# Attention and modulated layer on one core: layer products moved between the score rounds, V products behind Q

**Profiler page.** One profiled execution on the slowest core, in us unless ns is written; L12 is line 12 of the kernel. 1 busy time (PEld: TensorE's weight loads), 2 busy tenths in 40 slices (PEclk: granted clock), 3 DMA queues, 4 the chain that ended last, 5 costly groups with the idle time before them and its releaser, 6 DMA issues.

```text
span 2225.0 us, 60738 instructions
## 1 busy us (share of the span) xinstructions
PE 2201.1 (99%) x22636; PEld 1974.8 (89%) x22636; DVE 1893.7 (85%) x6738; ACT 1283.8 (58%) x5404; POOL 1059.7 (48%) x849
## 2 busy tenths in 40 slices
PE   7999999999999999999999999999999999999998
PEld 7898898988989988989889899889898998898887
DVE  6888888888888888888888888888888888888886
ACT  6465565565664655655656646556556466465563
POOL 3454544544534545445445345454354453554543
PEclk9999999999999999999999999999999999999999
DMA  5766666666667667566666676675666766766653
GB/s 210 208 181 189 200 177 195 202 186 195 189 180 204 182 187 203 176 195 202 186 195 191 178 207 179 189 202 174 195 201 184 198 189 180 204 181 187 202 168 95
DMA packets 165815, 419.71 MB, mean 189 GB/s; under 512 B 15632, under 2 KB 32784, under 8 KB 149008
## 3 DMA queue, kind: packets, MB, share of 16 engines
q1 hardware_dynamic: 165520, 415.83, 64.3%
HBM read 249.83 MB, written 165.94 MB: 187 GB/s over the span
## 4 chain that ended last, share of the span: by engine, by line
PE 94%; DVE 2%; DMA 2%; issue 1%; SPq 0%; POOL 0%; ACT 0%; POOLq 0%; DVEq 0%
PE B L876 16%; PE A L833 11%; PE B L835 11%; PE B L833 11%; PE B L834 11%; PE A L835 10%; PE A L834 10%; PE att L900 9%; PE att L916 5%; DMA p_blocks<-pB 1%; DMA pT<-p_blocks 1%; DVE S L615 0%; DVE S L625 0%; DVE pB L643 0%; DMA S<-in_wqkv 0%
## 5 line engine op out<-in xcount | busy, mean ns | idle before, releaser
L448 ACT ACTIVATE S<-S,nmax 128x129 f32<-128x129 f32 x2048 | 795.7, 405 | 792.0 <-DVE nmax L632 792.0
L365 POOL TENSOR_TENSOR S<-S,rz 128x512 f32<-128x512 f32 x512 | 555.5, 1110 | 1098.3 <-DVE rz L636 1098.3
L625 DVE CUSTOM_DVE_ANT_0 S<-S,maskb 128x129 f32<-128x129 f32 x2048 | 453.4, 287 | 18.6
L448 ACT ACTIVATION_READ_ACCUMULATOR S<-S,nmax 128x1 f32 x2048 | 415.0, 203 | 0.0
L615 DVE TENSOR_TENSOR S<-att,causal_scale 128x1032 f32<-128x1032 f32 (+2 forms) x256 | 308.8, 1226 | 13.2 <-PE att L900 5.9
L833 PE MATMUL A<-xT_hi,w_hi 128*128 128x256 f32 x1024 | 293.3, 286 | 0.3 <-DVE w_lo L574 0.2
L643 DVE STREAM_TRANSPOSE pB<-S 128x2048 f32<-128x2048 f32 x126 | 289.9, 2301 | 2.0 <-POOL S L365 2.0
L833 PE MATMUL B<-xT_hi,w_hi 128*128 128x256 f32 x1024 | 286.2, 280 | 2.3 <-DVE v L601 2.3
L835 PE MATMUL B<-xT_hi,w_lo 128*128 128x256 f32 x1024 | 286.4, 280 | 0.0
L834 PE MATMUL A<-xT_lo,w_hi 128*128 128x256 f32 x1024 | 286.0, 279 | 0.0
L835 PE MATMUL A<-xT_hi,w_lo 128*128 128x256 f32 x1024 | 285.9, 279 | 0.0
(11 more groups left out here) (102 smaller groups left out, 5274.4 us busy)
## 6 DMA issues: line engine op xcount, KB each, us to landing
p_blocks<-pB SPq DMA_DIRECT2D x126, 1024.0 KB, 4.9
pT<-p_blocks SPq DMA_DIRECT2D x504, 256.0 KB, 5.2
xT<-in_xt SPq DMA_DIRECT2D x64, 512.0 KB, 4.9
xin<-in_x SPq DMA_DIRECT2D x64, 512.0 KB, 6.1
vrow<-v_rows SPq DMA_DIRECT2D x64, 512.0 KB, 4.0
out<-xb SPq DMA_DIRECT2D x63, 512.0 KB, 6.7
maskb<-in_mask SPq DMA_DIRECT2D x64, 128.0 KB, 6.8
S<-in_wqkv SPq DMA_DIRECT2D x4, 512.0 KB, 8.0
```

Of the source, the lines that this page charges most:

```text
L365: nc.gpsimd.tensor_tensor(s, s, rz[:, b, heads].unsqueeze(2).to_broadcast([P, HC, P]), ALU.mult).then_inc(norm_done, 1)
L448: last = nc.scalar.activation(S[b][:, h, :], S[b][:, h, :], ACT.Exp, bias=nmax[:, b, h:h + 1], accum_out=zsum[:, b, h:h + 1])
L625: last = nc.vector.tensor_tensor_reduce(out=S[b][:, h, :], in0=S[b][:, h, :], in1=maskb[:, p.slot, b, :], scale=1.0, scalar=LOWEST, op0=AL ...
```

**Timings so far.**

| | before |
|---|---|
| median of 3 runs | 2226.29 us (2226.19 to 2226.69) |
| profiled execution | 2226.85 us, span 2225.0 us |
| granted TensorE clock, mean | 0.996 |
| TensorE matmuls busy | 2201.1 us, 99% |
| VectorE busy | 1893.7 us, 85% |
| ScalarE busy | 1283.8 us, 58% |
| GpSimd busy | 1059.7 us, 48% |
| chain that ended last | PE 94%, DVE 2%, DMA 2%, issue 1% |

**Task.**

```python
qkv = x @ c_attn_w + c_attn_b
q, k_word, v_word = split(qkv, 3)
k = concat([cond @ uk_w.T + uk_b, k_word]); v = concat([cond @ uv_w.T + uv_b, v_word])
scores = einsum("bhqd,bhkd->bhqk", q, k) / sqrt(32)
scores = where(kj <= qi + 1, scores, -10000.0) + mask
out = softmax(scores) @ v            # 128 x 129 per head
x = x + out @ c_proj_w + c_proj_b
# layer: Efou = x, y = cond
w = scale * weight * y[:, None, :]
w = w * rsqrt(sum(w * w, axis=2) + 1e-8)
x = x + einsum("boi,bil->bol", w, x.reshape(b, in_f, tokens))
```

**Modification.** In the steps from pair 2 on, the layer runs one step later, on pair p-2, into `B`: one half (24 matmuls) behind the first score round, the other half behind the second, followed by the first half of K. The third round is followed at once by the attention output of p-1, then the second half of K, the projection out, Q, and all of V of pair p. K goes to `A` bank 0 and `att` bank 3, Q to `att` banks 1 and 2, the attention output to the second banks of `A` and `B`, V to `A`. VectorE demodulates p-2 in one piece behind batch 0's maxima; all of batch 1's maxima stand behind the third round, ahead of the low part of the attention output. The V copies come last in its step. GpSimd normalizes batch 1 in one piece, and the load of V's row waits at another place in the DMA queue. Steps 0 and 1 have forms of their own; the last step keeps its order.

```diff
+        def k_columns(c):
+            return columns(A, c) if c < 2 else att[:, 3, 256 * (c - 2):256 * (c - 2) + 256]
+
+        def q_columns(c):
+            return columns(att[:, 1:3], c)
+
+        def av_bank(p, b):
+            if p.k >= PAIRS - 2:
+                return att[:, b, :]
+            return B[:, 1, :] if b else A[:, 1, :]
+
+        def v_bank(p, b):
+            return (A if 1 < p.k < PAIRS - 1 else B)[:, b, :]
 
...
-                    sp.wait_ge(v_kept, p.count(2, 2))
-                    load_vrow(p.at(1))
...
+                sp.wait_ge(v_kept, p.count(2, 2))
+                load_vrow(p.at(1))
                 take_p(p, 1)
...
                 normalize(p, 0, range(NC))
                 if back:
                     scale_y(p.at(-1), 0)
-                if ahead:
-                    normalize(p, 1, range(0, 1))
-                if back and ahead:
-                    scale_y(p.at(-1), 1)
-                normalize(p, 1, range(1 if ahead else 0, NC))
-                if not ahead:
+                normalize(p, 1, range(NC))
+                if back:
                     scale_y(p.at(-1), 1)
                 if ahead:
                     floor_mask(p.at(1))
...
                 if not back:
                     act.wait_ge(dn_step, 1)
                     nc.scalar.activation(dn_r, dn_u, ACT.Sqrt).then_inc(dn_root, 1)
-                if back:
-                    keep_yx_hi(p.at(-1), 1)
                 if ahead:
                     keep_q_hi(p.at(1), 0)
                     keep_q_hi(p.at(1), 1)
+                if back:
+                    keep_yx_hi(p.at(-1), 1)
 
...
-            def keep_k_lo(p):
+            def keep_k_lo(p, halves=range(NC)):
 
                 dve.wait_ge(khi_done, p.count(1, 1))
-                for c in range(NC):
-                    nc.vector.scalar_tensor_tensor(
-                        out=k_lo[:, c, :, 0:P], in0=columns(A, c).rearrange("p (b t) -> p b t", b=2),
+                for c in halves:
+                    last = nc.vector.scalar_tensor_tensor(
+                        out=k_lo[:, c, :, 0:P], in0=k_columns(c).rearrange("p (b t) -> p b t", b=2),
                         scalar=kbias[:, c:c + 1], in1=k_hi[:, c, :, 0:P].bitcast(F32), op0=ALU.add, op1=ALU.subtract)
+                    if c == 1:
+                        last.then_inc(klo_half, 1)
+                if halves[-1] < NC - 1:
+                    return
...
-                nc.vector.tensor_tensor(v[:, p.slot, b, :], B[:, b, :], vrow[:, b, :], ALU.add).then_inc(v_kept, 1)
+                nc.vector.tensor_tensor(v[:, p.slot, b, :], v_bank(p, b), vrow[:, b, :], ALU.add).then_inc(v_kept, 1)
...
             def step(p, back, ahead):
                 if not back:
                     return first_step(p)
+                if not ahead:
+                    keep_scores(p, 0)
+                    row_max(p, 0, 0, 6)
+                    keep_scores(p, 1)
+                    row_max(p, 0, 6, H)
+                    keep_scores(p, 2)
+                    row_max(p, 1, 0, H)
+                    return last_step(p)
                 keep_scores(p, 0)
                 row_max(p, 0, 0, 6)
                 keep_scores(p, 1)
                 row_max(p, 0, 6, H)
+                if p.k == 2:
+                    dve.wait_ge(dn_newton, 4)
+                if p.k > 1:
+                    demodulate(p.at(-2), B)
+                else:
+                    keep_v(p, 0)
+                    keep_v(p, 1)
                 keep_scores(p, 2)
                 row_max(p, 1, 0, H)
-                if not ahead:
-                    return last_step(p)
-                keep_v(p, 0)
-                if back:
-                    keep_aT_lo(p.at(-1), 0)
+                keep_aT_lo(p.at(-1), 0)
                 invert_sum(p, 0)
-                if back:
+                keep_aT_lo(p.at(-1), 1)
+                first_residual(p.at(-1), 0)
+                transpose_blocks(p, 0)
+                first_residual(p.at(-1), 1)
+                invert_sum(p, 1)
+                keep_k_lo(p.at(1))
+                keep_q_lo(p.at(1), 0)
+                transpose_blocks(p, 1)
+                keep_q_lo(p.at(1), 1)
+                keep_yx_lo(p.at(-1), 0)
+                keep_yx_lo(p.at(-1), 1)
+                if p.k > 1:
+                    keep_v(p, 0)
                     keep_v(p, 1)
-                    keep_aT_lo(p.at(-1), 1)
-                    first_residual(p.at(-1), 0)
-                transpose_blocks(p, 0)
-                if back:
-                    first_residual(p.at(-1), 1)
-                invert_sum(p, 1)
-                if back:
-                    keep_yx_lo(p.at(-1), 0)
-                if ahead:
-                    keep_k_lo(p.at(1))
-                if back:
-                    keep_yx_lo(p.at(-1), 1)
-                if ahead:
-                    keep_q_lo(p.at(1), 0)
-                    keep_q_lo(p.at(1), 1)
-                transpose_blocks(p, 1)
-                if p.k == 1:
-                    dve.wait_ge(dn_newton, 4)
-                if p.at(1).k < LAST.k:
-                    demodulate(p.at(-1), A)
 
...
-                if p.k > 2:
-                    pe.wait_ge(out_done, p.at(-3).count(2, 2))
+                if p.k > 1:
+                    pe.wait_ge(v_kept, p.at(-2).count(2, 2))
...
             def project_q(p, back):
                 for c in range(NC):
-                    if p.k > 1 and c % 2 == 0:
-                        pe.wait_ge(x1_done, p.at(-2).count(2, c // 2 + 1))
+                    if p.k == 1 and c == 0:
+                        pe.wait_ge(dn_step, 1)
                     w = slice(P * c, P * c + P)
-                    last = three_products(columns(B, c), [((w_hi[:, n, w], w_lo[:, n, w]), x_moving(p, n))
+                    last = three_products(q_columns(c), [((w_hi[:, n, w], w_lo[:, n, w]), x_moving(p, n))
                                                           for n in range(NC)])
                     if c % 2:
                         last.then_inc(q_done, 1)
@@ -869,40 +886,50 @@
             def project_v(p):
 
                 for b in range(2):
-                    pe.wait_ge(qlo_done, p.count(2, b + 1))
+                    if p.k > 1:
+                        pe.wait_ge(x1_done, p.at(-2).count(2, b + 1))
                     for n in range(NC):
                         x_h, x_l, w_h, w_l = xT_hi[:, p.slot, n, b, :], xT_lo[:, p.slot, n, b, :], w_hi[:, n, 2 * E:], w_lo[:, n, 2 * E:]
                         for m, (left, right) in enumerate(((x_h, w_h), (x_h, w_l), (x_l, w_h))):
-                            last = nc.tensor.matmul(B[:, b, :], left, right, start=(n == m == 0),
+                            last = nc.tensor.matmul(v_bank(p, b), left, right, start=(n == m == 0),
                                                     stop=(n == NC - 1 and m == 2))
                             if n == NC - 1 and m == 2:
                                 last.then_inc(v_done, 1)
                             yield
 
-            def scores_and_v(p, back):
+            def score_round(p, r):
+                units = ROUNDS[r]
+                if r:
+                    pe.wait_ge(s_kept, p.count(8, units[0]))
+                for n in units:
+                    b, c, at = n // NC, n % NC, n - units[0]
+                    to = slice(KPAD * at, KPAD * at + KPAD)
+                    for m, (q, k) in enumerate(((q_hi, k_hi), (q_hi, k_lo), (q_lo, k_hi))):
+                        for j in range(HC):
+                            rows = slice(HD * j, HD * j + HD)
+                            last = nc.tensor.matmul(att[:, j, to], q[rows, c, b, :], k[rows, c, b, :],
+                                                    start=(m == 0), stop=(m == 2))
+                last.then_inc(s_done, 1)
+
+            early_v = []
+
+            def scores_and_v(p, plan):
 
                 v_steps = project_v(p)
+                ready_for_scores(p)
+                for r, products in enumerate(plan):
+                    score_round(p, r)
+                    for _ in range(products):
+                        next(v_steps, None)
+
+            def ready_for_scores(p):
+
                 pe.wait_ge(qlo_done, p.count(2, 2))
                 pe.wait_ge(klo_done, p.count(1, 1))
-                if not back:
+                if p.k == 0:
                     pe.wait_ge(k_zero, 2)
                 if p.k > 1:
                     pe.wait_ge(alo_done, p.at(-2).count(2, 2))
-                for r, units in enumerate(ROUNDS):
-                    if r:
-                        pe.wait_ge(s_kept, p.count(8, units[0]))
-                    for n in units:
-                        b, c, at = n // NC, n % NC, n - units[0]
-                        to = slice(KPAD * at, KPAD * at + KPAD)
-                        for m, (q, k) in enumerate(((q_hi, k_hi), (q_hi, k_lo), (q_lo, k_hi))):
-                            for j in range(HC):
-                                rows = slice(HD * j, HD * j + HD)
```

(85 more changed lines are left out.)

**After the run.** The kernel now needs 4.0% more time.

| | before | after |
|---|---|---|
| median | 2226.24 us (2225.90 to 2226.69) | 2314.22 us (2311.81 to 2316.11) |
| ratio, 95% interval | | 1.0396 (1.0381 to 1.0412) |
| span of the profiled execution | 2225.0 us | 2314.2 us |
| granted TensorE clock, mean | 0.996 | 0.996 |
| TensorE matmuls busy | 2201.1 us | 2198.3 us |

The change makes the kernel 4.0% slower. TensorE does the same matmuls in the same busy time at the same clock; its share falls from 99% to 95% because the span grew by 89.2 us and its busy time did not grow. The forecast was slower, at 2288 us with a range to 2312; the time lies 2 us above that range.

What follows compares the result with a forecast made beforehand. TensorE was taken to bound the kernel; a 1.4 us stall minus 0.35 us gain gave 1.05 us a step, times 61 steps 64 us, so 2288 us, range 2248 to 2312.

Steps and rivals of the forecast that it cites:

- VectorE's chain needs 7.2 us from the third score round's start: VectorE, third round to low part: round 0.82, about 0.1 to start, 5.08 to negated maxima, 1.13 low part, small gaps.
- TensorE has 5.8 us of other work there and stalls 1.4 us: TensorE before batch 0's projection out: round 0.82, attention 1.89, half of K with turnaround 3.02; stall about 1.4 us each step.
- shorter score waits and one turnaround less win 0.35 us: Rounds two and three: copies ready in time behind layer and K halves, one turnaround saved; estimated gain 0.35 us per step.
- The sum: Whole kernel: 1.4 minus 0.35 is 1.05 us a step, times 61 steps 64 us, giving 2288 us.
- Start and end were said to cancel about: Kernel's start and end: small losses at the start about cancelled at the end.
- the demodulation adds little: VectorE before the third round's score copy: demodulation ends about when the third round does and adds little; no size given.
- attention and K might take longer and hide the stall: Strongest way to the other side, behind the third round: stall under 0.3 us, then 2215 us; chance of faster 0.05.

**Why the prediction had the direction right and the size too small.**

**Main cause of the outcome.** TensorE bounds this kernel, and the change makes it stand still once in every step: the projection out of batch 0 waits for the low part of the attention output, which VectorE makes only behind all sixteen row maxima of batch 1. The trace after shows 89.6 us of this wait in 62 waits; the span grew by 89.2 us in all. Made after 9 maxima instead of 16, with nothing else touched, the low part was in time, the wait fell to 1.0 us and the kernel took 2249.3 us instead of 2314.2. Made after 12, the wait fell to 15.5 us and the kernel took 2259.7 us. The Trainium skill, "PSUM — Partial Sum Buffer", section "Engine vs sequencer instructions", states that VectorE's queue is a strict FIFO; by that rule a ready operand is no help while older work stands ahead of its next user, and the trace agrees: the high part of batch 0 was done by 1037.27 us and its low part started at 1039.04, behind the maxima and their negation.

**That VectorE's chain needs 7.2 us from the third score round's start: right.** It was 7.19 us (1033.03 to 1040.22): round, copy, maxima, negation, low part. Before the change the low part stood behind all sixteen maxima too, and behind a copy of V; what changed was what TensorE had to do meanwhile. Before, V and the other half of K stood behind the round as well, and the projection was due 10.52 us after the round's start (1024.54 to 1035.06).

**That TensorE has 5.8 us of other work there and stalls 1.4 us: mis-sized.** It had 5.64 us (0.82 round, 1.89 attention, 2.93 half of K), so the stall is 1.55 us. The forecast took 3.02 us for the half of K, with a turnaround, and rounded up. Coming out of the stall costs 0.10 us more, which was not counted (the projection out takes 5.70 us instead of 5.60). Together that is 1.65 us a step where 1.4 was forecast.

**That shorter score waits and one turnaround less win 0.35 us: too much, and half of the reason was wrong.** Without the stall a step gains 0.28 us where the layer's first half takes 2.93 us, and 0.19 us in the 38 of 61 steps where it takes 3.02: V in one piece takes 5.70 us instead of 6.10 in three, the layer in two pieces 5.86 or 5.95 instead of 5.74. The score waits gave nothing. The 46.4 us that stood for them in the kernel before were gaps in the weight loads: from the last V product to the next score round it was 0.33 us before, with VectorE's copy just over, and it is 0.33 us in the changed kernel in front of the first round, where nothing is waited for. What is won are turnarounds between score or attention matmuls and full ones, each about 0.10 us: a step has six now and had eight. That gain is real: with the low part after 9 maxima, 14 of 61 steps took 33.56 to 33.67 us, against 33.96 before.

**The sum: this is the step that failed.** The forecast was 1.4 - 0.35 = 1.05 us a step and 64 us in all, with a range of 24 us upward from 2288 us. Measured: 1.65 - 0.19 = 1.46 us in most steps, 1.44 us in the mean, 88 us over 61 steps. The direction and the mechanism of the stall were right; two terms were mis-sized, the stall with its restart by 0.25 us and the gain by 0.16 us. An error of 0.39 us in the mean, repeated 61 times, is 24 us, the whole of that range, and the last 2 us took the time past its end. Start and end were said to cancel about. From the start to the first projection out the kernel takes 1.0 us less; from the last one to the end it takes 2.3 us more, as the last V products moved there.

**That the demodulation adds little: right for this order.** VectorE was idle for 0.51 us between it and the third round's scores. It holds only because half of K stands in front of the third round. With that half put back behind the round, the demodulation ended after the round, the copy followed it with no idle time, and of the 1.45 us wait about 0.7 remained (40.9 us in 62 waits); the kernel took 2276.2 us. So more work for TensorE alone does not cure the stall; the two queues have to be moved together.

**That attention and K might take longer and hide the stall: this did not happen.** They took 4.82 us behind the round, not more than counted, and nothing filled the gap.

**What stays open.** With the stall gone, the kernel is still 1% slower than before, since batch 1's attention then waits for its turned probabilities (27.4 us, 32 waits). The fetch of batch 0's probabilities and the store of batch 1's come closer together. The DMA queue's timeline, first of the kernel before, then with the low part after 9 maxima:

```profile
1007.12 0.32 SPq L272 DMA_DIRECT2D p_blocks<-pB  x1
1010.98 1.75 SPq L282 DMA_DIRECT2D pT<-p_blocks  x4
1016.56 0.34 SPq L272 DMA_DIRECT2D p_blocks<-pB  x1
...
1022.24 1.74 SPq L282 DMA_DIRECT2D pT<-p_blocks  x4
```

```profile
1017.39 0.34 SPq L286 DMA_DIRECT2D p_blocks<-pB  x1
1021.26 1.75 SPq L296 DMA_DIRECT2D pT<-p_blocks  x4
1024.58 0.34 SPq L286 DMA_DIRECT2D p_blocks<-pB  x1
...
1032.81 1.74 SPq L296 DMA_DIRECT2D pT<-p_blocks  x4
```

Batch 0's fetch and batch 1's store were issued 5.6 us apart and are now 3.3 us apart. Each fetch goes out once its store has landed: for batch 0 this takes 3.9 us in both, for batch 1 it took 5.7 us and now takes 8.2 us here (medians 5.3 and 7.0). So only the store that follows a fetch closely is slow. That the distance is the reason was only argued. The load of V's row was suspected and moved behind the fetch; the stores still took 6.1 us (median) and the wait was 30.7 us, so that load is not it. GpSimd, whose order of normalizing was changed as well, is another suspect that no run tested: the chain that ended last in the kernel with 9 maxima leads through it to one of these waits (start us, us, engine, tile, line).

```profile
1010.98 4.04 POOL S L379 x4
...
1018.17 4.05 POOL S L379 x4
1022.24 2.32 DVE pB L657
1024.58 8.21 DMA p_blocks<-pB
...
1034.12 6.07 DMA pT<-p_blocks
```

**What to carry to other kernels.**

When work is moved away from behind a long stage of another engine, add up on one side what the bounding engine still has to do until it needs the result, and on the other what stands in front of that result in the other engine's queue. The stall is the difference, and here it exceeded everything the move could gain. Before giving up such a move, look whether the operand's maker can be put in the middle of the long stage: one line moved among sixteen maxima was worth 65 of 88 us.
Where a stall is a difference of two sums, take each term from the starts in the timeline to a few hundredths of a microsecond, and widen the range by the error times the number of steps. Before a wait on weight loads is counted as a loss, compare the starts of the matmuls on both sides of it with a border of the same kind where nothing is waited for: here 46.4 us of such waits were worth nothing.

**What the runs showed of the hardware.**

A stall of 1.45 us in each step left the granted clock alone: it was 1.00 both in the stall and behind it. The kernel after (window, us, then busy us of PE, PEld, DVE, ACT and POOL, granted clock, DMA share, GB/s):

```profile
1038.60:1040.20 1.60, 0.13 (x2) 0.00 (x0) 1.57 (x10) 1.60 (x9) 0.00 (x0) 1.00 0.18 69
1040.20:1044.00 3.80, 3.78 (x16) 3.12 (x17) 1.68 (x6) 3.80 (x22) 3.60 (x4) 1.00 0.00 0
```

Some slightly longer gaps did not leave it alone. With the low part made after 9 maxima and the load of V's row moved behind the fetch of the probabilities, one attention output waited 1.89 us, within a stretch of 2.90 us in which matmuls were busy for 1.12 us, and then the granted clock fell. That kernel, in the same columns:

```profile
1013.40:1016.30 2.90, 1.12 (x36) 0.81 (x32) 2.52 (x14) 2.90 (x17) 0.00 (x0) 1.00 0.99 297
1016.30:1018.50 2.20, 2.09 (x33) 1.74 (x34) 2.20 (x17) 2.20 (x12) 0.00 (x0) 0.55 0.90 292
1018.50:1020.00 1.50, 1.50 (x8) 1.50 (x9) 1.47 (x13) 1.21 (x5) 0.01 (x1) 0.53 0.38 152
1020.00:1022.00 2.00, 2.00 (x19) 2.00 (x18) 0.86 (x4) 2.00 (x11) 2.00 (x3) 1.00 0.03 8
```

In the second and third of these stretches, 3.7 us together, the clock was near its lower level of 1.2 GHz (0.55 and 0.53), then at 2.4 GHz again. The attention output and the half of K behind it took 4.80 + 3.68 = 8.48 us instead of 1.88 + 2.83 = 4.71 in the next step, 3.77 us more for a wait of 1.89. The length of the gap alone does not decide it: in the same kernel another such wait, of 1.90 us until 1640.35, left the clock at its upper level:

```profile
1638.40:1640.40 2.00, 0.10 (x8) 0.08 (x7) 1.86 (x14) 2.00 (x11) 0.00 (x0) 1.00 0.99 374
1640.40:1642.40 2.00, 2.00 (x40) 1.80 (x41) 2.00 (x15) 2.00 (x11) 0.00 (x0) 1.00 0.68 162
```

The Trainium skill, "TensorE: Matmul & The Clock Gate", section "What's actually happening", names the same two levels and activity of the array as what sets them; the trace agrees in the levels, and in that the fall came behind a gap, though not behind every gap.

Going from score matmuls (32 rows each) to full ones costs about 0.11 us. TensorE's timeline of the kernel after, behind a first round:

```profile
1023.10 0.38 PE L850 MATMUL B<-yx_hi,l_hi 128*128 128x256 f32 x1
1023.33 0.28 PE L851 MATMUL B<-yx_lo,l_hi 128*128 128x256 f32 x1
...
1023.55 0.28 PE L850 MATMUL B<-yx_hi,l_hi 128*128 128x256 f32 x1
1023.67 0.28 PE L851 MATMUL B<-yx_lo,l_hi 128*128 128x256 f32 x1
```

The first matmul is followed by the next 0.23 us later, the same pair further in the group 0.12 us later. The other way it is about 0.10 us: the last V product is followed by the score round 0.33 us later, by another V product 0.23 us later. V in three pieces had four such borders more, and they make up its 0.40 us.
